# Decoder layer: preamble reordered, similarity mixing placed in steps 8 and 9, second normalization in two groups

## The diff under test

The preamble loads x first, in four pieces, with the masks and the first head's weights on ScalarE's queue. The context products move into step 1, one item per slot, and the top-k searches run from step 2 to step 8. In step 0 the gate values and first decays stand behind or between the first projections. The similarities are read back in step 8 and take their sigmoid there; masks, transposes and the symmetric sum stand in step 9. After step 10 x takes the mixed term in one pass per tile, in two groups of four tiles; a shift that is constant along each row is subtracted later by GpSimd, as the second normalization isn't changed by it. The buffers of attention are ordered anew so that these areas are free in time. `gate_w` is loaded already transposed. The diff, cut to its core:

```diff
+FIRST_DECAYS = 3
+
+
+def items_at(place, step):
+
+    table = FILL[place]
+    if step == 0:
+        table = FILL[0] if place == FIRST_DECAYS else {} if place == 0 else table
+    return table.items()
+
+
+def tiles_of(step):
+
+    return [] if step < 2 else [step - 2] if step < HEADS else [HEADS - 2, HEADS - 1] if step == HEADS else []
...
-        sp.dma_start(ctok.rearrange("p (n d) -> p n d", d=CTX),
-                     dram["ctx"].rearrange("b s d -> (b s) d").rearrange("(n p) d -> p n d", p=P)).then_inc(ctx_in, 16)
-        sp.dma_start(wqk[:, 0:CTX], dram["Wcq"]).then_inc(ctx_in, 16)
-        sp.dma_start(wqk[:, CTX:2 * CTX], dram["Wck"]).then_inc(ctx_in, 16)
-        sp.dma_start(masks[:, :], dram["masks"]).then_inc(masks_in, 16)
-        sp.dma_start(acc[:, :, :], dram["x"].rearrange("b s d -> (b s) d").rearrange("(n p) d -> p n d", p=P)).then_inc(x_in, 16)
+        x_rows = dram["x"].rearrange("b s d -> (b s) d").rearrange("(n p) d -> p n d", p=P)
+        for i in range(4):
+            sp.dma_start(acc[:, 2 * i:2 * i + 2, :], x_rows[:, 2 * i:2 * i + 2, :]).then_inc(x_in[i], 16)
...
+            if s == HEADS:
+
+                sp.wait_ge(at_done, 4 * HEADS)
+                sp.wait_ge(qk_used, 4 * HEADS)
+                sp.wait_ge(qe_done, 2 * HEADS)
+                sp.wait_ge(sq_done, 6 * HEADS)
+                sp.wait_ge(silu_done, 10 * HEADS)
+                sp.dma_start(t["simb"], dram["sim"].rearrange("n p m -> p n m")).then_inc(simb_in, 16)
...
-        context_products(pe)
...
+        def mix_turn(n):
+
+            pe.wait_ge(am_done, 2 * (n // 2) + 2)
+            if n < 2:
+                pe.wait_ge(conv_step, 30 * HEADS)
+            else:
+                pe.wait_ge(mix_done, n - 1)
+            for k in range(2):
+                last = nc.tensor.transpose(bankA[n % 2][:, k * P:(k + 1) * P], t["am"][:, n // 2 * 2 + k, (n % 2) * P:(n % 2 + 1) * P], ident)
+            last.then_inc(am_turned, 1)
...
+                if s == 0 and slot == FIRST_DECAYS:
+                    scalar_products()
                 fill(slot)
+                if s == 1 and slot < 11:
+                    context_products(pe, slot, slot + 1)
+                if s == HEADS + 1 and 2 <= slot < 2 + TT_N:
+                    mix_turn(slot - 2)
                 if A and 6 <= slot < 10:
                     norm(A, slot - 6)
+                if s == 0 and slot == 0:
+                    gate_logits()
...
+        act.dma_start(masks[:, :], dram["masks"]).then_inc(masks_in, 16)
+        for i in (1, 2, 0, 3, 4):
+            act.dma_start(wbuf[0][:, :, i, :], head_weights(i, 0)).then_inc(w_in[0], 16)
+        nc.scalar.preload_act_table_set(LN_EXP)
         act.wait_ge(masks_in, 16)
-        context_copies(act)
-        nc.scalar.preload_act_table_set(LN_EXP)
...
+        def sigmoids():
+
+            act.wait_ge(simb_in, 16)
+            act.wait_ge(at_done, 4 * HEADS)
+            act.wait_ge(qk_used, 4 * HEADS)
+            act.wait_ge(kt_copied, 4 * HEADS)
+            act.wait_ge(mix_in, 48)
+            a(gam[:, 1:2], gam[:, 0:1], ACT.Sigmoid).then_inc(gam_done, 1)
+            a(t["am"], t["simb"], ACT.Sigmoid, scale=1.0 / 16).then_inc(sig_done, 1)
+            act.wait_ge(gam_done, 3)
+            act.wait_ge(sig_done, 1)
+            a(t["am"], t["am"], ACT.Copy, scale=gam[:, 2:3]).then_inc(sig_done, 1)
...
+                if s == 0 and slot == 0:
+                    gate_values()
                 fill(slot)
+                if s == 0 and slot == FIRST_DECAYS:
+                    scalar_values()
+                if s == 1 and slot < 11:
+                    context_copies(act, slot, slot + 1)
+                if s == HEADS and slot == 7:
+                    sigmoids()
...
+        def mix_mask(n):
+
+            if n == 0:
+                dve.wait_ge(sig_done, 2)
+            dve.wait_ge(topk_step, 2 * ROUNDS * (n + 1))
+            v.scalar_tensor_tensor(out=t["am"][:, n, :], in0=t["simb"][:, n, :], scalar=thr[:, n:n + 1], in1=t["am"][:, n, :],
+                                   op0=ALU.is_ge, op1=ALU.mult).then_inc(am_done, 1)
+
+        def mix_add(n):
+
+            dve.wait_ge(am_turned, n + 1)
+            dve.wait_ge(am_done, n + 1)
+            v.tensor_tensor(t["simb"][:, n, :], t["am"][:, n, :], bankA[n % 2][:, 0:SEQ], ALU.add).then_inc(mix_done, 1)
...
-                if A and slot == 0:
-                    topk(A, 0, 8)
+                if tiles and slot == 0:
+                    topk(tiles[0], 0, 8)
+                if not A and tiles and slot == 5:
+                    topk(tiles[0], 8, 2 * ROUNDS)
+                if not A and tiles and slot == 9:
+                    gamma_parts()
+                    topk(tiles[1], 0, 2 * ROUNDS)
+                if s == HEADS + 1 and slot < TT_N:
+                    mix_mask(slot)
+                if s == HEADS + 1 and 3 <= slot < 3 + TT_N:
+                    mix_add(slot - 3)
...
+        for n in range(TT_N // 2):
+            turn_rows(n)
         first = base(0, 0)
         first(0)
+        for n in range(TT_N // 2, TT_N):
+            turn_rows(n)
+        logits()
         first(1)
...
+        for i in range(2):
+            for g in range(2):
+                inv_std(i, g)
+        for n in range(TT_N):
+            keep_x2(n)
...
-        for n in range(TT_N):
-            v.scalar_tensor_tensor(out=am[:, n, :], in0=simb[:, n, :], scalar=thr[:, n:n + 1], in1=am[:, n, :], op0=ALU.is_ge,
-                                   op1=ALU.mult).then_inc(f_am, 1)
-        dve.wait_ge(f_am, TT_N)
-
-        for n in range(TT_N):
-            dve.wait_ge(f_tr_mm, n + 1)
-            v.tensor_tensor(simb[:, n, :], am[:, n, :], tr[n % 2][:, 0:SEQ], ALU.add).then_inc(f_ls, 1)
-        dve.wait_ge(f_ls, TT_N)
-
-        dve.wait_ge(f_rstd, 2)
-        link(v.tensor_scalar(small[:, 0, :], rstd[:, 0, :], gam[:, 3:4], None, ALU.mult))
-        link(v.tensor_tensor(small[:, 2, :], small[:, 0, :], mv[:, 0, :, 0], ALU.mult))
-
-        for n in range(TT_N):
-            v.tensor_scalar(xn2[:, n, :], acc[:, n, :], mv[:, 0, n, 0:1], small[:, 0, n:n + 1], ALU.subtract, ALU.mult).then_inc(f_term, 1)
-        for n in range(TT_N):
-            dve.wait_ge(f_term, n + 1)
-            v.scalar_tensor_tensor(out=xn2[:, n, :], in0=simb[:, n, :], scalar=gam[:, 2:3], in1=xn2[:, n, :], op0=ALU.mult,
-                                   op1=ALU.add).then_inc(f_term, 1)
-        for n in range(TT_N):
-            dve.wait_ge(f_term, TT_N + n + 1)
-            v.tensor_tensor(acc[:, n, :], acc[:, n, :], xn2[:, n, :], ALU.add).then_inc(f_x2, 2)
-        moments(1)
-        dve.wait_ge(f_mv, 2 * TT_N)
-        dve.wait_ge(f_rstd, 4)
-        for n in range(TT_N):
-            v.tensor_scalar(xn2[:, n, :], acc[:, n, :], mv[:, 1, n, 0:1], rstd[:, 1, n:n + 1], ALU.subtract, ALU.mult).then_inc(f_xn2, 1)
+        def shifts(g):
+
+            cols = slice(g * TT_N // 2, (g + 1) * TT_N // 2)
+            dve.wait_ge(f_rstd, 2 * g + 2)
+            link(v.tensor_scalar(shift[:, 0, cols], rstd[:, 0, cols], gam[:, 3:4], None, ALU.mult))
+            v.tensor_scalar(shift[:, 1, cols], shift[:, 0, cols], 1.0, None, ALU.add).then_inc(f_term, 1)
+            v.tensor_tensor(shift[:, 2, cols], shift[:, 0, cols], mv[:, 0, cols, 0], ALU.mult).then_inc(f_term, 1)
+            dve.wait_ge(f_term, 2 * g + 2)
+
+        def mixed(g):
+
+            for n in range(g * TT_N // 2, (g + 1) * TT_N // 2):
+                dve.wait_ge(t["mix_done"], n + 1)
+                v.scalar_tensor_tensor(out=acc[:, n, :], in0=acc[:, n, :], scalar=shift[:, 1, n:n + 1], in1=simb[:, n, :], op0=ALU.mult,
+                                       op1=ALU.add).then_inc(f_x2, 1)
+
+        def normalized(g):
+
+            dve.wait_ge(f_mv, TT_N + (g + 1) * TT_N // 2)
+            dve.wait_ge(f_rstd, 4 + 2 * g + 2)
+            for n in range(g * TT_N // 2, (g + 1) * TT_N // 2):
+                v.tensor_scalar(xn2[:, n, :], acc[:, n, :], mv[:, 1, n, 0:1], rstd[:, 1, n:n + 1], ALU.subtract, ALU.mult).then_inc(f_xn2, 1)
+
+        moments(0, 0)
+        moments(0, 1)
+        shifts(0)
+        mixed(0)
+        moments(1, 0)
+        shifts(1)
+        mixed(1)
+        normalized(0)
+        moments(1, 1)
+        normalized(1)
...
+            g.tensor_scalar(acc[:, n, :], acc[:, n, :], shift[:, 2, n:n + 1], None, ALU.subtract).then_inc(f_fix, 1)
```

More of the change, by code:

```diff
@@ L91, in run_heads, with number @@
         step(head(s), head(s - 1), head(s - 2), head(s - 3))
+def number(A, B, C, E):
+    return A.h if A else B.h + 1 if B else C.h + 2 if C else E.h + 3
 def four(kind):
@@ L123, in order_table @@
         for place in PLACES:
-            for stage, items in FILL[place].items():
+            for stage, items in items_at(place, step):
                 if 0 <= step - LAG[stage] < HEADS:
@@ L188, in attention @@
     gate = [sb(f"gate{i}", [P, T]) for i in range(2)]
[L190 to L193, removed]
+    R = sb("R", [P, BATCH, DH])
```

(158 more changed lines are left out.)

182 lines of the change are left out of this document (71 added, 111 removed).

## The computation

```python
x = x + attention(layernorm(x), Wq, Wk, Wv, Wb, Wa, ...)      # 8 heads

sim = einsum('bnd,bmd->bnm', ctx @ Wcq.T, ctx @ Wck.T) / 16   # does not depend on x
A = sigmoid(sim) * (sim >= the 76th largest of its row)
A = (A + swapaxes(A, -1, -2)) * 0.5
gamma = sigmoid(gamma_raw)
x = x + (1 - gamma) * layernorm(x) + gamma * A

xn = layernorm(x)
logits = xn @ gate_w.T                                        # top 2 of 8 experts
x = x + base_mlp(xn) + weighted sum of 2 expert_mlp(xn)
```

## Where the time went without the edit

| | before |
|---|---|
| median of 3 runs | 1000.08 us (999.56 to 1003.83) |
| profiled execution, its own time | 998.55 us |
| its span in the profile | 996.6 us |
| TensorE busy | 858.3 us (86%) |
| VectorE busy | 533.6 us (54%) |
| ScalarE busy | 388.7 us (39%) |
| GpSimd busy | 338.0 us (34%) |
| mean granted TensorE clock | 0.936 of full speed |

### Profiler output for the unedited kernel

How to read it: one execution, slowest core, us unless ns; L and a number is a source line. 1 busy time by engine, 2 the same in 40 slices (tenths; PEclk the granted TensorE clock), 3 DMA queues, 4 the chain that set the end, 5 groups by cost and what they waited for, 6 DMA issues and landing times.

```text
span 996.6 us, 16682 instructions
## 1 busy us (share of the span) xinstructions
PE 858.3 (86%) x5818; PEld 602.2 (60%) x5819; DVE 533.6 (54%) x1233; ACT 388.7 (39%) x834; POOL 338.0 (34%) x646
## 2 busy tenths in 40 slices
PE   6586869999999999999999966841899999999993
PEld 3434447676666776766867844641666667666662
DVE  1368756887877878868878731357431111111113
ACT  2353735555555546644565411102222222222220
POOL 0004754746458257455473580000050000000005
PEclk9998969999999999999999995995699999999997
DMA  7301113102120130031011101019428011111104
GB/s 208 110 0 33 37 22 76 21 8 69 23 63 14 23 75 14 10 75 22 13 33 22 38 1 27 1 57 372 159 74 287 26 32 32 32 32 32 32 17 127
DMA packets 100627, 58.46 MB, mean 59 GB/s; under 512 B 62088, under 2 KB 95952, under 8 KB 100560
## 3 DMA queue, kind: packets, MB, share of 16 engines
q1 hardware_dynamic: 99024, 53.38, 19.7%
q0 software_dynamic: 1536, 4.20, 1.4%
HBM read 43.00 MB, written 14.55 MB: 58 GB/s over the span
## 4 chain that ended last, share of the span: by engine, by line
PE 70%; DVE 8%; POOL 6%; ACT 6%; issue 5%; DMA 4%; SPq 1%; POOLq 0%; ACTq 0%; DVEq 0%
PE bank L1478 15%; PE bank L523 11%; PE bank L1524 8%; PE bank L531 3%; PE bank L653 3%; POOL inv L1223 2%; DVE y L936 2%; POOL term L1220 2%; PE bank L580 2%; PE bank L638 2%; PE bank L676 2%; PE bank L657 2%; PE bank L652 2%; PE bank L1509 2%; PE bank L537 2%
## 5 line engine op out<-in xcount | busy, mean ns | idle before, releaser
L936 DVE SCALAR_TENSOR_TENSOR y<-bank,cwh,y 128x510 f32<-128x510 f32 (+2 forms) x240 | 177.7, 743 | 65.2 <-ACT y L748 61.3
L523 PE MATMUL bank<-xnT,wbuf 128*128 128x512 f32 x320 | 161.5, 629 | 7.0 <-DVE y L936 6.6
L1478 PE MATMUL bank<-f_wgu,f_xgT 128*128 x368 | 118.8, 466 | 0.0
L1732 DVE TENSOR_TENSOR f_act<-f_sg,bank 128x352 f32<-128x352 f32 x62 | 32.2, 521 | 142.5 <-PE bank L1478 140.5
L1220 POOL TENSOR_TENSOR term<-inv,blk 128x126 f32<-128x126 f32 (+22 forms) x248 | 87.4, 352 | 54.4 <-DMA blk<-a_blocks 35.6
L523 PEld LDWEIGHTS bank<-xnT,wbuf 128*128 128x128 f32 x320 | 56.3, 196 | 69.2 <-issue 53.6
L1223 POOL TENSOR_TENSOR inv<-inv,term 128x126 f32<-128x126 f32 (+22 forms) x248 | 91.2, 368 | 19.4
L1803 POOL DMA_INDIRECT f_back<-slots_y,f_slot x16 | 15.4, 962 | 228.1 <-DMA slots_y<-f_yb 221.5
L1524 PE MATMUL bank<-f_wdn,f_actT 128*128 (+1 forms) x372 | 91.5, 387 | 0.8 <-ACT f_actT L1594 0.8
L1581 ACT ACTIVATE f_sg<-bank 128x352 f32<-128x352 f32 x62 | 28.7, 463 | 161.3 <-PE bank L1478 161.3
L1478 PEld LDWEIGHTS bank<-f_wgu,f_xgT 128*128 128x128 f32 x368 | 66.2, 190 | 36.8 <-issue 7.6
(11 more groups left out here) (209 smaller groups left out, 1572.1 us busy)
## 6 DMA issues: line engine op xcount, KB each, us to landing
f_wgu<-in_exp_gu SPq DMA_DIRECT2D x8, 1408.0 KB, 9.2
f_wdn<-in_exp_dn SPq DMA_DIRECT2D x8, 640.0 KB, 10.1
blk<-a_blocks SPq DMA_DIRECT2D x16, 256.0 KB, 3.9
slots_x<-oT SPq DMA_DIRECT2D x24, 128.0 KB, 1.8
f_xg<-slots_x SPq DMA_DIRECT2D x24, 128.0 KB, 2.0
slots_y<-f_yb SPq DMA_DIRECT2D x23, 128.0 KB, 1.7
wbuf<-in_Wk SPq DMA_DIRECT2D x16, 128.0 KB, 3.6
wbuf<-in_Wv SPq DMA_DIRECT2D x16, 128.0 KB, 3.5
```

Of the source, the lines that this page charges most:

```text
L523: last = mm(bankA[p % 2][:, :], wbuf[A.par][:, kt, wblk, :], xnT[:, kt, (p % 2) * 512:(p % 2 + 1) * 512], start=kt == 0, stop=kt == 1)
L936: v.scalar_tensor_tensor(out=y[p % 2][:, :, k:], in0=src[:, :, 0:SEQ - k], scalar=cwh[A.par][:, cb, 3 - k:4 - k], in1=y[p % 2][:, :, k:], ...
L1478: last = mm(gu[c][:, 0:FFH], xt[:, k, :], wgu[:, e, k, at:at + FFH], start=k == 0, stop=k == 1)
L1732: v.tensor_tensor(av[:, par, half * FFH:(half + 1) * FFH], sg[:, half, :], gu[2 * half + 1][:, 0:FFH], ALU.mult).then_inc(f_act, 1)
```

## On the chip

New time over old: 0.9513, so faster.

The changed kernel takes 951.46 us (median of 4 runs, 948.88 to 952.10); the kernel before takes 999.82 us in the same comparison (4 runs, 998.40 to 1003.83). The ratio is 0.9513 with a 95% interval of 0.9489 to 0.9537: 48.4 us less. The profiled execution took 951.51 us, with a span of 949.5 us.

What follows compares the result with a forecast made beforehand. TensorE was taken as the limit mid-kernel, chains of waits at the start and transition. Start -22, transition -16 and steps 8 and 9 +5 gave -33 us: 966 us, range 951 to 981.

Steps and rivals of the forecast that it cites:

- The start of the projections: Kernel start: with x loaded first, normalization at about 12 us, 16 earlier; first projections near 22 us, 30 earlier.
- The gates behind the projections: Kernel start: gate values, their products and first decays go behind the first projections, taking some 14 us off the path.
- The decays inside step 0: Step 0: the first decays moved into it come back as a cost of 3 us.
- Top-k out of step 0: Step 0, bounded by VectorE: the top-k search leaves it, taken as a gain of 5 us.
- The context in step 1: Step 1: the context's two large groups are hidden only in part in TensorE's idle time; charged 10 us.
- The start as a whole: Kernel start: -30 for the projections, -5 for top-k, +3 for decays, +10 for the context, sum -22 us.
- The mixing at the transition: After attention: the 7.90 us similarity read, masking, transposes and symmetric sum leave the path, within the transition's -16 us.
- The transition as a whole: From attention to the logits: the logits' start moves from 705.08 to about 689 us, -16 us.
- Steps 8 and 9: Steps 8 and 9: sigmoids, masks, transposes and the last two tiles' top-k now sit there, costing +5 us.
- The other side: Later steps: context delays the block inversion's input, VectorE work falls on the scan's chain; 1007 us; chance of slower 0.02.

## Looking back

### Why the prediction was right in direction and short by 15 us

The forecast was 966 us, with 951 to 981 as its range; 951.46 us was measured. That it lies inside is luck: it is 0.46 us from the edge, and one of the four runs, 948.88, is outside. The forecast gave 33 us of gain as -22 for the start, -16 for the transition and +5 for steps 8 and 9.

Three terms used below: the context products are the matmuls from which the similarities come; the gram of a head is VectorE's first masked product of it, one step behind its projection; the slots are placed when the router has numbered the rows of each expert.

The main cause of the 48.4 us is that work which the next item doesn't need left two serial stretches: the context products no longer stand ahead of x's normalization, and the mixing of the similarities no longer stands behind the last attention step. With the mixing put back there, the kernel took 966.5 us, 15.0 more than the changed one. With the context ahead of x's normalization and the gate values, scalar products and first decays ahead of the first projections, it took 967.3 us, 15.8 more; the context alone gave 961.4 us, the gates alone 953.3. The two large pieces add up to 30.8 us, but they were not put back together, and up to some 3 us of the first may be slower logits and products, which its profile has at a lower granted clock. The other 17.6 us were not put back one by one: with context, gates and top-k all back, the attention still ended 7.9 us ahead of the kernel before, and with the mixing back, the stretch from the attention's end to the placed slots was still 5.9 us shorter than before (55.4 against 61.3 us). That is 13.8 of them by single profiles; the last 3.8 stay open.

- **The start of the projections.** Predicted near 22 us, 30 earlier; measured 19.76, 32 earlier. The first cause is right: with the context put back ahead of x's normalization, that moved from 10.8 to 25.5 us and the first projections from 19.76 to 34.39.
- **The gates behind the projections, counted as 14 us in full.** Wrong in what it is worth. With gate values, scalar products and first decays put ahead of the projections again, these began 12.1 us later, but head 0's gram only 5.6, and the kernel took 1.9 us more (953.3 us; its runs were 949.8 to 955.0). Beside the context put back it was 5.9 more (967.3 against 961.4). The decays inside step 0 were charged with 3 us; with the scalar products they held the chain there for 5.3.
- **Top-k out of step 0, worth 5 us.** Wrong. With context and gates back, having the top-k in steps 0 to 7 gave 966.7 us and having it in steps 2 to 8 gave 967.3. Head 0's gram moved by 1.9 us and head 7's by 5.0 in these profiles, and 3.8 of that came back behind head 7's gram, where the late place has two tiles to search.
- **The context in step 1, charged with 10 us.** Wrong in size. The charge took the groups' 7.07 and 7.17 us as they stood in the preamble, and TensorE's idle time from a window of 20 us. In step 1 the same 8 and 16 matmuls were busy 4.28 and 4.51 us, and TensorE's idle time from the gram of head 0 to that of head 1 was 14.6 us before and 4.8 now. By the profiles the context costs step 1 between 0.8 us (64.0 with it, 63.2 without) and 4.6 us (65.6 and 61.1).
- **The start as a whole, -22 us.** It came out near 29 us at head 7's gram, ahead of the cost of steps 8 and 9. The gates and the top-k were counted too high, the context in step 1 was charged too high, and the 7.9 us by which the attention was still ahead with all three back had no term of their own. By that kernel's chain 2.1 us of them are an earlier normalization and 3.0 the scalars that the first decays no longer wait for; 1.6 are a shorter time of the gates' logits that nothing in the change explains. So that -22 is as close as it is comes from errors that partly cancel.
- **The mixing at the transition.** Right in mechanism: with the mixing put back behind the last attention step, 19.1 us of the chain held nothing else.
- **The transition as a whole, -16 us.** Too small: 25.1 us were measured. The sum stopped at the logits' start, which moved by 19.2 us relative to the attention's end. From there to the placed slots another 5.9 us went, as the logits took 3.74 instead of 6.97 us (granted clock 1.00) and half of the first expert product was done before them. This isn't all gain: with the logits put first again they took 7.00 us, but the product took 6.79 instead of 8.20 in its two halves, the stretch was only 2.8 us longer, and the kernel stayed at 950.9 us. No gain from this order is shown at the end.
- **Steps 8 and 9, +5 us.** Near in size, its cause not shown. The lead shrank from 29.1 us at head 7's gram to 24.7 at the attention's end, as this stretch took 111.1 us instead of 106.7. But in the four other kernels with the same program there it took 108.0 to 112.5 us, and with the mixing taken out of it 110.0: what it costs can't be told from the scatter.
- **The other side, 1007 us.** It supposed that context and mixing would delay the block inverses and the scan in every later step. Head 2 to head 7 kept 26.7 to 29.1 us of lead at their grams, so nothing of that kind happened.
- **Not foreseen.** Behind the placed slots 2.7 us were lost again (272.1 us to the end instead of 269.4). The chain shows one wait of 2.15 us at 697.79 that nothing in the profile releases. It isn't the whole cause: with the logits put first the chain has no such wait, and the end still took 271.3 us.

### What to carry to other kernels

Ask of each item in a serial stretch whether the next one needs its result, and move what nobody needs yet into a stage where another engine or another latency already sets the pace. Price the moved work by its busy time in the new place, not by its share of the old chain, and price the delay at the end of the kernel: the gates' chain moved the first projections by 12.1 us and the end by 1.9, within the spread of the runs, the context moved them by 14.6 and the end by 10. When an item's start moves, carry the sum on to the next point that all engines share.

### What the runs showed of the hardware

- The same matmuls were quicker in the middle of the work than in the preamble. By form, the kernel before and then the changed one (busy us, mean ns of one, idle before):

```profile
L467 PE MATMUL bank<-aT,TT 64*128 64x256 f32 x16 | 7.2, 639 | 0.8 <-ACT aT L477 0.8
L462 PE MATMUL bank<-aT,TT 64*64 64x512 f32 x8 | 7.1, 1060 | 0.5 <-ACT TT L477 0.5
```

```profile
L520 PE MATMUL bank<-kT,vtok 64*128 64x256 f32 x16 | 4.5, 402 | 0.0
L515 PE MATMUL bank<-kT,vtok 64*64 64x512 f32 x8 | 4.3, 615 | 0.0
```

  With the context put back ahead of x's normalization the median of the 64x512 product was 1057 ns again. The profile gives a granted clock of 1.00 for both stretches, so its record doesn't show why; durations have to be read beside it at the start of a program.
- At the transition of the changed kernel TensorE waited 10.45 us before its first transpose, and from 650.0 to 655.2 us, with the first transposes in it, the granted clock was 0.50, which is 1.2 of 2.4 GHz. The Trainium skill, page "TensorE: Matmul & The Clock Gate", section "What's actually happening", says that the array falls back to 1.2 GHz when it has been idle. This trace agrees, with 0.50 right behind the wait. When the logits came first they ran at 0.50 too (7.00 us); behind a product of 4.03 us they ran at 1.00 (3.74 us). A product ahead didn't always do that: with the context put back they took 5.74 us at a mean of 0.62 behind a product of 4.69, and with the mixing put back 6.04 us at 0.59 behind one of 4.43.
- ScalarE's table load for the logarithm took 1.28 us at the transition, under the first statistics of VectorE, which end later. The Trainium skill, page "ScalarE: Activation LUTs", section "What ACT_TABLE_LOAD costs", gives about 1283 ns for such a load; the trace agrees.
- Stretches with the same program differ from profile to profile: the gram of head 2 came at 192.1 us in the changed kernel and at 187.0 in the one with the mixing put back, which differs only from step 8 on. Single profiles don't settle effects of a few us.
